# Transposes of y written to the two banks of Y, with the relu behind them in one piece or two

### What is the reference?

```python
adj = adj.at[:, idx, idx].set(1.0)
eps_eye = 1e-05 * jnp.eye(N, dtype=x.dtype)
for l in range(L):                                   # L = 7
    x0 = x
    q = x @ W_attn[l].T + b_attn[l]
    s = jax.nn.sigmoid(jnp.einsum('bid,bjd->bij', q, x))
    s = (s + eps_eye) * adj
    s = s / jnp.sum(s, axis=-1, keepdims=True)
    x = jnp.einsum('bij,bjd->bid', s, x)
    x = jax.nn.relu(x @ W0[l].T + b0[l])
    x = jax.nn.relu(x @ W1[l].T + b1[l])
    x = x + x0
return x @ Wf.T + bf
```

### What does the change do?

The transposes of y are written to the two banks of Y, two chunks each, and each pair of them raises `t_done`. The relu to tT reads both banks in one instruction in half steps that hold exponentials (p >= 1 and k = 5, 7, 9, 11: 28 items), and in the other 84 items it is two instructions, each waiting for its own pair of transposes. At the end, chunks 2 and 3 of batch 15 are stored from SyncE instead of ScalarE, and the guard for the final use of Y's banks waits for the last tT.

```diff
@@ tensor engine
                     elif bank in ("YA", "YB"):
-                        pe.wait_ge(yn_ready, 2 * ITEMS)
+                        pe.wait_ge(tT_ready, ITEMS)
...
                     pe.wait_ge(yn_ready, 2 * n + h + 1)
                     for c in range(2 * h, 2 * h + 2):
-                        ins = tp(M[:, chunk(c)], yn[:, c, :], ident[0:P, 0:P])
-                    if h:
-                        ins.then_inc(t_done, 1)
+                        ins = tp(Y[:, h, chunk(c % 2)], yn[:, c, :], ident[0:P, 0:P])
+                    ins.then_inc(t_done, 1)
@@ sync engine
+                when_emptied(sp, ("conv", B - 1, 2))
+                sp.dma_start(out_rows[B - 1][:, 2:4], X[:, B - 1, 2:4]).then_inc(end_stored[1], 16)
@@ scalar engine
-                def t_out(n):
-                    l = layer_of(n)
+                def t_out(n, pieces):
+
+                    l, w = layer_of(n), 2 * P
                     if n == 0:
                         act.wait_ge(first_loaded, first_value)
-                    act.wait_ge(t_done, n + 1)
-                    fn(tT[:], M[:, 0:N], ACT.Relu, bias=b0[:, l:l + 1]).then_inc(tT_ready, 1)
+                    if pieces == 1:
+                        act.wait_ge(t_done, 2 * n + 2)
+                        fn(tT[:].rearrange("p (h w) -> p h w", w=w), Y[:, :, 0:w], ACT.Relu,
+                           bias=b0[:, l:l + 1]).then_inc(tT_ready, 1)
+                        return
+                    act.wait_ge(t_done, 2 * n + 1)
+                    fn(tT[:, 0:w], Y[:, 0, 0:w], ACT.Relu, bias=b0[:, l:l + 1])
+                    act.wait_ge(t_done, 2 * n + 2)
+                    fn(tT[:, w:], Y[:, 1, 0:w], ACT.Relu, bias=b0[:, l:l + 1])\
+                        .then_inc(tT_ready, 1)
...
                     if n:
-                        t_out(n - 1)
+                        t_out(n - 1, 1 if p >= 1 and step is not None else 2)
...
-                t_out(n)
+                t_out(n, 2)
...
-                for rows in ((0, 1), (2, 3)):
-                    when_emptied(act, ("conv", m1, rows[0]))
-                    act.dma_start(out_rows[m1][:, rows[0]:rows[1] + 1],
-                                  X[:, m1, rows[0]:rows[1] + 1]).then_inc(end_stored[1], 16)
+                when_emptied(act, ("conv", m1, 0))
+                act.dma_start(out_rows[m1][:, 0:2], X[:, m1, 0:2]).then_inc(end_stored[1], 16)
```

### What does the profiler show before the change?

The page is one execution under the profiler, slowest core; times in us unless marked ns, Lnnn a source line. Parts: engine busy times, 40 slices in busy tenths (PEclk is TensorE's granted clock), DMA queues, the critical chain, the costliest instruction groups (busy, mean ns, idle before and its releaser), DMA issues.

```text
span 1414.9 us, 22908 instructions
## 1 busy us (share of the span) xinstructions
PE 1384.6 (98%) x8508; PEld 1030.5 (73%) x8508; DVE 936.2 (66%) x2762; ACT 830.8 (59%) x1478; POOL 167.7 (12%) x212
## 2 busy tenths in 40 slices
PE   6999999999999999999999999999999999998998
PEld 4666767777777767777777777777777777776797
DVE  3666776667665876567766677665766567566774
ACT  3444457654676458664575646765467644677673
POOL 1011000010001110111111101111011110011122
PEclk9999999999999999999999999999999999999999
DMA  6300100020001210022000220002100111001031
GB/s 174 121 18 1 63 11 1 11 89 31 2 1 65 83 39 1 0 78 87 9 30 3 85 78 14 24 21 85 61 9 30 39 60 53 8 30 46 35 105 47
DMA packets 45128, 61.83 MB, mean 44 GB/s; under 512 B 2289, under 2 KB 44378, under 8 KB 45018
## 3 DMA queue, kind: packets, MB, share of 16 engines
q1 hardware_dynamic: 43715, 59.78, 12.2%
q10 hardware_dynamic: 1303, 0.58, 0.1%
HBM read 56.06 MB, written 4.10 MB: 43 GB/s over the span
## 4 chain that ended last, share of the span: by engine, by line
PE 93%; DVE 2%; ACT 2%; SPq 1%; DMA 1%; issue 1%
PE Y L455 27%; PE L L445 25%; PE M L472 8%; PE Z L434 7%; PE M L426 7%; PE L L513 4%; PE M L464 3%; PE L L633 3%; PE L L505 2%; PE L L521 1%; DMA bf_rows<-in_bf_rows 1%; PE L L487 1%; PE L L629 1%; PE L L601 1%; SPq L910 1%
## 5 line engine op out<-in xcount | busy, mean ns | idle before, releaser
L445 PE MATMUL L<-qT,xT 128*125 128x500 f32 x896 | 431.4, 583 | 0.0
L455 PEld LDWEIGHTS Y<-zaug,S 125*125 125x125 f32 x3584 | 408.5, 187 | 11.2 <-issue 11.1
L455 PE MATMUL Y<-zaug,S 125*125 125x129 f32 x3584 | 416.5, 273 | 0.0
L1556 DVE TENSOR_TENSOR S<-S,adjT 125x500 f32<-125x500 f32 x448 | 301.2, 690 | 121.1 <-ACT S L1140 111.4
L1140 ACT ACTIVATE S<-L 125x500 f32<-125x500 f32 x448 | 253.5, 587 | 45.9 <-PE L L445 45.8
L1563 DVE SCALAR_TENSOR_TENSOR ysum<-zaug,Y 125x258 f32<-125x258 f32 x224 | 95.0, 424 | 202.7 <-PE Y L455 202.2
L445 PEld LDWEIGHTS L<-qT,xT 128*125 128x125 f32 x896 | 150.2, 188 | 103.0 <-issue 85.7
L1147 ACT ACTIVATE tT<-M,b 128x500 f32<-128x500 f32 x112 | 75.8, 677 | 145.4 <-PE M L464 145.2
L1136 ACT ACTIVATE zaug<-Z 125x512 f32<-125x512 f32 x112 | 66.9, 597 | 152.8 <-PE Z L434 152.4
L987 POOL TENSOR_TENSOR rstd<-var_eps,neg_half 125x4 f32<-125x4 f32 (+1 forms) x66 | 71.8, 1088 | 669.9 <-DVE var_eps L1455 578.9
L434 PEld LDWEIGHTS Z<-w0T,xT 128*125 128x125 f32 x896 | 113.6, 189 | 36.1 <-issue 36.1
(11 more groups left out here) (250 smaller groups left out, 1391.7 us busy)
## 6 DMA issues: line engine op xcount, KB each, us to landing
adjT<-in_adjT SPq DMA_DIRECT2D x18, 976.6 KB
adjN<-in_adj SPq DMA_DIRECT2D x16, 976.6 KB
adj<-in_adjT SPq DMA_DIRECT2D x14, 976.6 KB
X<-in_x SPq DMA_DIRECT2D x15, 250.0 KB
out_x<-X SPq DMA_DIRECT2D x14, 250.0 KB
w1g<-in_w1g SPq DMA_DIRECT2D x1, 640.0 KB
w2g<-in_w2g SPq DMA_DIRECT2D x1, 640.0 KB
wqT<-in_wqT SPq DMA_DIRECT2D x1, 384.0 KB
```

The lines of the kernel that those rows point to most:

```text
L445: mm(LOGIT[c], x_of(n)[:, chunk(c)], qT[:], start=True, stop=True)\
L455: ins = mm(y_out(ic), S[:, jc, chunk(ic)], zaug[a][:, jc, :], start=(jc == 0), stop=(jc == C - 1))
L1556: tt(S[:, c, :], S[:, c, :], adjT[m % LANES][m // LANES % 2][0:P, c, :], ALU.mult).then_inc(S_ready, 1)
```

### How fast was the old version?

| | |
|---|---|
| time, median of 3 | 1416.6 us (1416.39 to 1416.92) |
| the profiled execution's own time | 1416.8 us |
| its span in the profile | 1414.9 us |
| TensorE matmul busy | 1384.6 us (98%) |
| TensorE weight load busy | 1030.5 us (73%) |
| VectorE busy | 936.2 us (66%) |
| ScalarE busy | 830.8 us (59%) |
| chain that ended last | TensorE 93%, VectorE 2%, ScalarE 2% |
| granted TensorE clock | 1.0 of full speed throughout |

### What happened to the run time?

About level: a run takes 0.47% less time than it did.

The kernel after the change takes 1409.8 us, the median of 5 runs (1409.45 to 1411.48), against 1416.7 us before in the same comparison. The ratio is 0.9953, with a 95% interval of 0.9943 to 0.9964: faster by 0.47%, or 6.9 us.

What follows compares the result with a forecast made beforehand. The prediction took TensorE, busy 98% of the span, to bound the kernel. Its sum was 1416.6 - 6.7 - 0.5 = about 1409.5 us, between 1405.5 and 1413.5.

Steps and rivals of the forecast that it cites:

- TensorE bounds the kernel, and the stall ahead of the second linear is the prize: TensorE, busy 98% of the span, gains only from its own stalls; the second linear product loses 0.19 us waiting for tT.
- 35 items gain 0.19 us each, 6.7 us: Items with a logits product between transpose pairs, no other before the second linear: tT 0.2 us sooner covers 0.19, total 6.7 us.
- The 35 items with adjacent pairs gain 0 to 1.5 us, 0.5 us in the sum: Where the two transpose pairs follow each other, pieces start perhaps 0.36 us apart, tT comes about as before: 0 to 1.5 us.
- the way to slower: Each piece costs nearly a whole relu's slot on ScalarE, delaying tT and first sigmoid in adjacent-pair items: some 1420 us; slower 0.05.
- Items with exponentials and those with another product in between: nothing: The 28 exponential items keep one relu with a product in between: nothing; only items without another product before second linear were credited.
- The store: a few tenths at most: At the end, SyncE takes one of two stores ScalarE issues in 0.81 us: at most a few tenths saved, unless queue backed up.
- the main term: The 6.7 us from about 35 items whose second linear product stops losing 0.19 us to the wait for tT.

### Why was the prediction right, and what it did not see?

The main cause of the 6.9 us is that the relu's last piece is half as wide. The second linear product could not start until the relu of the transposed y was done, and lost 0.19 us each time (1.03 us of the chain of waits where a product of the same size took 0.84). With pieces of 250 columns (0.467 us each, the whole relu 0.677) tT is ready 0.2 us sooner, and the product takes 0.84. An item is one round of one batch, 112 in all; in 35 of them a logits product stands between the two pairs of transposes and nothing more ahead of the second linear, and there the whole 0.19 us is gained: 6.8 us.

- **TensorE bounds the kernel, and the stall ahead of the second linear is the prize.** Right. It is busy 98% in both kernels, and the end came 6.9 us sooner with the same matmuls.
- **35 items gain 0.19 us each, 6.7 us.** Right: 0.194 us each, 6.8 us. Wherever the pairs stand apart, the first piece was done 0.14 to 0.99 us before the second began. The new place is no part of it: with one relu over both banks of Y in every item the kernel took 1417.0 us, a ratio of 1.0002 to the kernel before. With the pieces and the transposes back in M, and a wait that keeps TensorE and ScalarE out of M at the same time, the product again took 0.84 us, but the wait cost 7.7 us and the kernel took 1419.1 us. The pieces make the gain; the second bank frees them of the wait. The prediction had not asked what the move to Y was for.
- **The 35 items with adjacent pairs gain 0 to 1.5 us, 0.5 us in the sum.** Mis-sized, though inside its bounds: they gave 1.2 us. Two pieces hold ScalarE 0.15 us longer than one relu (the second starts 0.367 us after the first and takes 0.461, 0.83 against 0.68), but the first can start as soon as the first pair is there, 0.213 us before one relu could. So in 27 items tT came 0.06 us sooner, and in four, where the first piece started 0.17 us before, 0.03. In four (k = 3 or 4 of pairs 1 to 3) it came 0.15 us later: there ScalarE was busy with earlier work when both pairs were ready, so nothing was won at the start, and the pieces took 0.73 us on the chain where one relu took 0.57. That is a mild form of what the prediction named as the way to slower, two pieces dearer than one relu; it decided four items only, 0.6 us in all. With these 35 and the last item put back to one piece the kernel took 1412.1 us.
- **Items with exponentials and those with another product in between: nothing.** Right, to 0.01 us each.
- **The store: a few tenths at most.** Right in that it adds nothing: with both stores from ScalarE the kernel took 1409.9 us, and the tail behind VectorE's last addition was 4.8 us both ways.
- **Not foreseen: 1.0 us is given back.** Behind seven of the 35 items that gain 0.19 us, VectorE's addition to xT now ends last, and the next q product waits for it (0.10 or 0.19 us). The prediction took every 0.19 us as if TensorE were the only limit up to the end of the round.
- **Not foreseen: a stretch at the lower clock, 0.4 us**, told below.

So 6.7 + 0.5 = 7.2 us forecast against 6.8 + 1.2 + 0.2 - 1.0 - 0.4 + 0.1 = 6.9 us: the main term was right, and that the smaller errors nearly cancel (the adjacent and the last item 0.9 us too low, 1.4 us of waits and clock left out) was luck.

The four that lose show how much more two pieces cost on ScalarE than one relu. The chain of waits of the kernel before in k = 4 of pair 3:

```profile
518.07 1.52 ACT h L1241 x4
519.59 0.57 ACT tT L1147
520.17 0.04 issue
520.21 1.10 PE M L472 x2
```

The same in the kernel after:

```profile
516.11 1.52 ACT h L1251 x4
517.63 0.36 ACT tT L1154
517.99 0.37 ACT tT L1156
518.36 0.04 issue
518.40 1.11 PE M L471 x2
```

0.57 us for one relu becomes 0.36 + 0.37 = 0.73 us for two when ScalarE comes late: the difference is, within 0.01 us, the 0.15 us lost. The Trainium skill, page "ScalarE: Activation LUTs", section "Rules for kernel authors", budgets some 0.3 us for every activation and 0.83 ns for each element; by that, an estimate, 250 and 500 columns take 0.51 and 0.72 us and differ by 0.21. The traces agree on the difference, 0.677 - 0.467 = 0.21 us; each duration is some 0.04 us shorter here.

### What carries over to other kernels?

Where a product waits for an eviction (ScalarE reading a result out of PSUM) whose input arrives in two parts, only the last part counts: cut the eviction there if the engine is idle when the first part comes, give each part a PSUM bank of its own so that no wait comes with the cut, and leave it whole where the engine is late, since the cut cost 0.15 us of its time here. Read the stall from what the product takes of the chain beside an equal product (1.03 against 0.84 us), not from the idle time of the weight load, which stayed at 47.4 us of 55.8 when the stall was gone in 35 items and smaller in 31 others. And take off what the next engine in line can't follow: here 1.0 of 6.8 us.

### What did the runs show of the hardware?

The granted clock of TensorE fell in one place of the profiled execution of the kernel after, behind a wait of 2.13 us for xT in the last pair of batches (p = 7, k = 11). Each row gives a stretch and its length in us, the busy time of TensorE's matmuls, its weight loads, VectorE, ScalarE and GpSimd, then granted clock, DMA share, GB/s:

```profile
1288.00:1291.00 3.00, 1.36 (x6) 0.90 (x7) 3.00 (x6) 0.94 (x3) 0.39 (x2) 1.00 0.29 87
1291.00:1294.00 3.00, 3.00 (x17) 3.00 (x16) 0.52 (x3) 2.39 (x6) 0.00 (x0) 0.51 0.32 127
1294.00:1296.00 2.00, 2.00 (x18) 2.00 (x18) 0.84 (x4) 1.97 (x3) 0.00 (x0) 0.88 0.33 128
```

0.51 of full speed, in the row from 1291 to 1294 us, is the lower level, 1.2 GHz. The y sum of that half step took 5.00 us instead of 3.71, but from the z product to the first transpose of y it is 7.08 us instead of 6.67: only 0.4 us was lost, since before TensorE had waited 0.9 us behind the y sum for exponentials, and no longer does. In the kernel with both stores from ScalarE, TensorE waited 2.14 us in the same place:

```profile
1288.00:1291.00 3.00, 1.12 (x4) 0.66 (x5) 3.00 (x7) 0.96 (x2) 0.62 (x2) 1.00 0.27 73
1291.00:1294.00 3.00, 3.00 (x29) 3.00 (x29) 1.08 (x4) 2.79 (x6) 0.00 (x0) 1.00 0.33 127
```

There the clock stayed full. The other kernels add to it. The one with two pieces only where the pairs stand apart, in Y, waited 2.14 us there and kept the full clock; the one with the pieces in M waited 2.07 us and fell to 0.51, which cost it 0.5 us. The kernel before and the one with one relu over both banks waited 1.94 us and kept it. So a wait of about this length brings the lower clock in one execution and not in another, and the longer wait is not the one that brings it; what decides it is open.
